# Attention: the value products between the score pair and the maxima pair of each half step

**Profiler page.** How to read it: one execution, slowest core, us unless ns; L and a number is a source line. 1 busy time by engine, 2 the same in 40 slices (tenths; PEclk the granted TensorE clock), 3 DMA queues, 4 the chain that set the end, 5 groups by cost and what they waited for, 6 DMA issues and landing times. The chain is left out here.

```text
span 984.3 us, 17580 instructions
## 1 busy us (share of the span) xinstructions
PE 896.4 (91%) x6772; PEld 617.5 (63%) x6772; DVE 642.0 (65%) x1105; ACT 552.1 (56%) x837; POOL 340.2 (35%) x351
## 2 busy tenths in 40 slices
PE   4279999999898999999779999999989799999997
PEld 3123444444658999999653344444445799999997
DVE  7588989998451111111497778888769579866685
ACT  2138877777243233233324776675657477777883
POOL 7597674000001232231240431011002536766541
PEclk9559999999699999999885999999899999999999
DMA  7779493502459999997773517260002457777875
GB/s 262 171 223 213 120 202 71 97 3 69 163 194 403 379 343 343 343 324 256 161 198 67 135 59 139 90 132 25 2 26 99 132 167 214 229 237 234 276 206 146
DMA packets 58759, 176.03 MB, mean 179 GB/s; under 512 B 8480, under 2 KB 32416, under 8 KB 45952
## 3 DMA queue, kind: packets, MB, share of 16 engines
q1 hardware_dynamic: 42464, 139.26, 47.1%
q0 software_dynamic: 13008, 29.37, 11.0%
q10 hardware_dynamic: 3216, 6.43, 1.8%
HBM read 133.48 MB, written 40.50 MB: 177 GB/s over the span
## 5 line engine op out<-in xcount | busy, mean ns | idle before, releaser
L1124 DVE TENSOR_REDUCE a_neg_row<-ps_ring 128x2 f32<-128x1024 f32 x256 | 307.2, 1220 | 59.4 <-PE ps_ring L833 57.9
L993 ACT ACTIVATE a_probs<-ps_ring 128x1024 f32<-128x1024 f32 x256 | 261.5, 1025 | 107.5 <-PE ps_ring L848 107.2
L867 PE MATMUL ps_out<-a_probs,a_vaug 128*32 128x256 f32 x2048 | 168.7, 403 | 3.1 <-ACT a_out_sb L999 2.2
L833 PE MATMUL ps_ring<-a_ka,a_qa 52*128 52x512 f32 (+1 forms) x512 | 124.3, 487 | 33.0 <-DMA a_ka<-scratch_k_scr 21.0
L848 PE MATMUL ps_ring<-a_qa,a_ka 56*128 56x512 f32 (+1 forms) x512 | 132.7, 515 | 5.7 <-DVE a_neg_row L1124 5.4
L1425 ACT ACTIVATE e_hid<-ps_ring,e_wts 128x128 f32<-128x128 f32 x184 | 52.2, 370 | 116.3 <-PE ps_ring L1513 75.8
L848 PEld LDWEIGHTS ps_ring<-a_qa,a_ka 56*128 56x128 f32 (+1 forms) x512 | 49.4, 189 | 94.8 <-issue 56.8
L833 PEld LDWEIGHTS ps_ring<-a_ka,a_qa 52*128 52x128 f32 (+1 forms) x512 | 53.4, 205 | 65.9 <-ACT a_probs L993 21.3
L867 PEld LDWEIGHTS ps_out<-a_probs,a_vaug 128*32 128x32 f32 x2048 | 41.6, 109 | 81.7 <-issue 75.9
L1513 PEld LDWEIGHTS ps_ring<-e_xst,e_wts 128*128 128x128 f32 x736 | 87.3, 195 | 2.0 <-issue 0.8
L1513 PE MATMUL ps_ring<-e_xst,e_wts 128*128 128x128 f32 x736 | 87.6, 278 | 0.6 <-DVE e_xst L1594 0.6
(11 more groups left out here) (316 smaller groups left out, 1406.1 us busy)
## 6 DMA issues: line engine op xcount, KB each, us to landing
a_probs<-in_w SPq DMA_DIRECT2D x32, 1024.0 KB, 5.4
e_wts<-in_w SPq DMA_DIRECT2D x23, 1156.0 KB, 8.5
e_wts<-in_w SPq DMA_DIRECT2D x23, 1024.0 KB, 7.9
a_qa<-scratch_q_scr SPq DMA_DIRECT2D x28, 384.0 KB, 8.8
a_ka<-scratch_k_scr SPq DMA_DIRECT2D x28, 384.0 KB, 7.4
scratch_q_scr<-a_qst POOLq DMA_DIRECT2D x36, 256.0 KB, 4.1
scratch_k_scr<-a_kst POOLq DMA_DIRECT2D x9, 512.0 KB, 13.6
scratch_q_scr<-a_qst SPq DMA_DIRECT2D x12, 256.0 KB, 3.2
```

The lines of the kernel that those rows point to most:

```text
L833: ins = pe.matmul(to[:, par], qa[rows, b % 2, g, p, qt * P:(qt + 1) * P], ka[rows, b % 2, g, p], start=True, stop=True)
L867: ins = pe.matmul(m.ps_out[VW * h:VW * (h + 1), cols], vaug[:, b % NV, kc, HG * g + h], probs[:, t % 3, h, cols], start=(kc == 0 and half ...
L993: nc.scalar.activation(probs[:, t % 3, 2 * half:2 * half + 2], unit("s", n), ACT.Exp, scale=HD ** -0.5).then_inc(exp_done, 1)
L1124: dve.tensor_reduce(neg_row[:, s % 3, qt, :, p], unit("m", n), AX.X, ALU.max, negate=True).then_inc(mx_read, 1)
```

**Starting point.**

| what | value |
|---|---|
| time, median of 3 runs | 981.71 us (975.98 to 990.45) |
| profiled execution, own time | 986.22 us |
| its span | 984.3 us |
| TensorE (PE) matmul busy | 896.4 us, 91% |
| VectorE (DVE) busy | 642.0 us, 65% |
| ScalarE (ACT) busy | 552.1 us, 56% |
| granted TensorE clock, mean | 0.935 of full |
| from 150 to 200 us: PE, DVE, ACT busy of 50 us | 50.00, 47.09, 39.05 |

**Reference program.**

```python
# layer 0: rotary embedding and a linear position bias on the scores
scores = jnp.einsum('bqhd,bkhd->bhqk', q, k) * scale + bias[None]
attn = jax.nn.softmax(scores, axis=-1)
out = jnp.einsum('bhqk,bkhd->bqhd', attn, v)
...
# layer 1: projections before and after
scores = jnp.einsum('bhqd,bhkd->bhqk', qh, kh) / jnp.sqrt(jnp.float32(D_K))
attn = jax.nn.softmax(scores, axis=-1)
x = jnp.einsum('bhqk,bhkd->bhqd', attn, vh)
...
x = x + _L0_xattn_ref(_layernorm(x, axis=-1), ctx_1024, ctx_1024, 16)
x = x + _L0_ffn_ref(...)
x = x + _L1_xattn_ref(_layernorm(x, axis=-1), ctx_1024, ctx_1024, ...)
x = x + _L1_ffn_ref(...)
```

**Patch.** In each half step TensorE issues the value products of the step before directly after the score pair, and the maxima pair (with the rare transposes of `early`) after them. All instructions, buffers and the order of the ring's units stay.

```diff
                 for t in steps:
                     for half in range(2):
                         scores(2 * t + half)
+                        weigh(t - 1, half)
                         maxima_scores(2 * (t + AHEAD) + half)
                         early(t, half)
-                        weigh(t - 1, half)
                         for job in jobs_at.get((t, half), []):
```

**Outcome.** Slower: a run takes 2.7% more time than it did.

The changed kernel takes 1016.48 us (median of 6 runs, 1004.95 to 1035.86) against 983.75 us before (6 runs): the ratio is 1.0271, 95% interval 1.0217 to 1.0325. The ratio leaves out two of the six changed runs, 1022.40 and 1035.86 us, which lie more than 1.5% above the fastest one, and so it is smaller than the quotient of the medians; 2.71% of 983.75 us are 26.7 us. The profiled execution took 1006.91 us, its span is 1005.1 us, 20.8 us longer than the span before. From the starts of the score pairs, 11.9 us of that lie in the first attention (188.83 to 200.77 us from its first to its last score pair), 8.0 us in the second (227.10 to 235.08 us), and 0.9 us elsewhere.

The account below looks back on a forecast made before the run. The prediction took the three-unit ring's loop over the later maxima pair to bound quiet attention steps; 8 us for the loop plus 6 us for waits on the copy of the sums made +14 us, 996 us, range 982 to 1010 us.

Parts of the forecast that it names:

- What bounds the stretch: Quiet attention half steps: the ring's loop over the later maxima pair, 2.66 us per two halves, against 2.46 us for TensorE/VectorE.
- The strongest way to the other side: Attention steps: VectorE's queued work covers the later maxima pair, steps shrink towards 2.46 us, 8 us back, 973 us.
- the wait for the exponentials: Quiet attention steps: one maxima pair in two waits for ScalarE's exponentials; issued later, this wait mostly goes.
- The loop: Quiet attention steps: maxima pair 0.90 us, VectorE start 0.53 us, reduction 1.23 us; with stall about 2.75 us, 0.14 us over before.
- How many steps: Both attentions: 112 steps with both kinds of pair, 16 us if all quiet; half counted, 8 us.
- The copy of the sums: Once per attention slot: value products wait for ScalarE's copy, now delaying the maxima pair; 0.2 us on 28 slots, 6 us.

**Why the prediction was right in its direction and too small.**

The forecast was 996 us, 982 to 1010 us, with the largest chance on a change within 2%; the kernel became slower as forecast, but by 2.71% and with a median beyond that range.

**The main cause.** With the value products in front of it, each maxima pair (the scores that VectorE reduces to maxima) is issued about 0.6 us later after its score pair (0.89 to 1.01 us instead of 0.33 to 0.39 us). Score and maxima pairs share a ring of three PSUM units, so the score pair (the scores that ScalarE turns into exponentials) two half steps on has to wait for that reduction. The loop from a score pair over value products, maxima pair and reduction to the next score pair became 2.82 us long, where a step of two half steps had taken 2.61 us. This is shown: with the new order in the second half of each step alone, a quiet slot (four steps of the first attention with few other jobs) rose from 11.35 to 11.93 us, as far as with both halves (11.92 us), and the kernel took 1.0267 times the time before against 1.0271. With the reductions cut to half the keys (0.69 instead of 1.22 us), the quiet slot took 11.21 us in the new order against 11.35 us in the old one, and both kernels took 0.9835 times the time before, each within 0.7%.

**What bounds the stretch: right.** The prediction named the ring's loop over the late maxima pair and set aside the sum of TensorE's or VectorE's work (1.23 us per half step each). After the change VectorE waited 84.9 us ahead of its reductions instead of 59.4 us, for equal work.

**The strongest way to the other side: did not come.** It was that VectorE has enough work queued that a late pair never starves it, while the wait for the exponentials goes, at 973 us. That wait does go, but with the reductions cut to half the keys, which take VectorE out of the way, the new order gained 0.14 us per quiet slot on balance; over 28 slots that would be 4 us (an estimate), not the 8 us that were put on it, and at full reductions the loop more than eats it.

**The loop: right in kind, short in size.** The prediction made it 2.66 us plus 0.09 us for a pair that starts after a stall, 2.75 us. Measured were 2.82 us: the handover from the reduction to the score pair, left out, took 0.04 us, the way from the stalled score pair to the value products 0.44 us where the sum had 0.42 us (0.33 + 0.09), and VectorE's start 0.54 us where it had 0.53 us. So the step that had been read lost 0.21 us and not 0.14 us. That this size was short did little harm: the four steps of a quiet slot lost 0.58 us together, 0.145 us each, which by luck is about the 0.14 us of the forecast.

**How many steps: this is the step that failed.** The prediction charged half of 112 steps, 8 us, because steps with transposes or projections would be longer than the loop anyway. The slots did not bear that out. In the quiet slots, from score pair to score pair, three of four steps lost 0.18, 0.14 and 0.20 to 0.22 us; only the fourth, in which the sums are transposed (3.20 us before), was nearly spared, with 0.04 to 0.07 us. The six of them lost 0.58 us each (71.54 - 68.08 us over six); on 28 slots that alone would be 16 us (an estimate). Slots with more jobs differ: two in the second attention became shorter (14.97 to 14.74 us and 14.90 to 14.50 us), but most lost more, up to 1.74 us. The 22 slots of the 28 that ran at the full clock in both profiles lost 16.6 us together, 0.76 us each, so that 28 such slots would lose 21 us (an estimate) where the sum had 8 us. An example is slot 6 of the second attention, which went from 13.30 to 14.86 us. The windows of that slot, before and after:

```profile
610.96:624.26 13.30, 13.28 (x110) 5.90 (x110) 11.53 (x15) 8.72 (x10) 0.00 (x0) 1.00 0.66 183
```

```profile
627.16:642.02 14.86, 14.24 (x110) 6.01 (x109) 11.45 (x15) 8.81 (x10) 0.00 (x0) 1.00 0.56 158
```

Same number of instructions, 1.56 us more, 0.6 us of it idle time of TensorE. With the reductions cut to half the keys this slot took 13.21 us in the old order and 13.69 us in the new one: about 0.5 us is a cost of the order on TensorE around the jobs, and the other 1.1 us hang on the reduction. One way is in the trace after the change: VectorE gets to its other work later, and a projection on TensorE waits for it, which cost TensorE no idle time before.

```profile
629.06 1.13 PE L763 MATMUL ps_misc<-a_wo,a_ctx_t 128*128 128x256 f32 x4 [0.41 <-DVE a_att L1102]
```

So on the whole the jobs did not shield their steps from the loop.

**The copy of the sums: wrong.** The prediction put 0.2 us on each of 28 slots, 6 us, because the value products ask for ScalarE's copy one pair earlier. The profile has 1.6 us of such waits after the change and 2.2 us before, and the new order in the second half of each step alone, where no value product that was moved waits for a copy, lost the whole amount. So 6 of the 14 us forecast came from a term that the runs do not show, and without it the forecast would have been further off.

**What was not in the sum: VectorE's delays reach TensorE, and the clock can fall behind them.** In slot 5 of the first attention (12.82 us before, 15.30 us after) the timeline of the changed kernel reads:

```profile
130.12 2.38 POOL L440 TENSOR_TENSOR a_kst<-a_kf,a_kst 128x1024 fp32r<-128x1024 f32 x1
130.59 1.96 DVE L1130 CAST a_neg_max<-a_neg_row 128x32 fp32r<-128x32 f32 x1
...
133.46 0.30 PE L704 MATMUL ps_misc<-ident,a_neg_max 128*64 128x128 f32 x1 [0.94 <-DVE a_att L1102]
...
134.59 0.51 PE L848 MATMUL ps_ring<-a_qa,a_ka 56*128 56x512 f32 x2 [0.83 <-DVE a_neg_row L1124]
```

A 32-element cast that takes 0.19 us elsewhere (206.90 us in the same trace) took 1.96 us and ended at 132.55 us, just after GpSimd's operation (132.50 us). The Trainium skill, page "SBUF — State Buffer", section "Who interferes with whom", says that a VectorE instruction in a mode with two ports, which a cast can enter, contends with GpSimd for a shared pair of ports: whoever issues first has the pair for the whole instruction, and the other is blocked. The trace agrees with that, by the 1.96 us. In the kernel before, the same cast met a shorter GpSimd operation and took 0.65 us. In both kernels with the new order in one half alone it met the long one again (1.93 and 2.14 us) and the slot took 15.34 and 18.51 us; with the reductions cut to half the keys it took 0.19 us in the old order and 0.56 us in the new one, and the slot 12.79 and 12.04 us.

TensorE then idled 0.94 and 0.83 us, and the granted clock in the windows that follow (the number before the DMA share) was:

```profile
135.00:136.00 1.00, 1.00 (x14) 0.47 (x12) 0.67 (x1) 0.86 (x1) 0.74 (x1) 1.00 0.88 320
136.00:137.00 1.00, 1.00 (x12) 0.20 (x8) 0.86 (x1) 0.74 (x2) 0.00 (x0) 0.57 1.02 383
137.00:138.00 1.00, 1.00 (x8) 0.50 (x4) 0.36 (x1) 1.00 (x2) 0.00 (x0) 0.50 1.06 339
138.00:139.00 1.00, 1.00 (x12) 0.20 (x8) 0.83 (x1) 0.57 (x2) 0.00 (x0) 0.50 1.01 218
139.00:140.00 1.00, 1.00 (x12) 0.31 (x4) 0.39 (x1) 0.62 (x1) 0.00 (x0) 0.72 1.16 342
```

A clock of 0.50 is the lower level, 1.2 GHz; half steps without a job took 1.92 to 1.99 us at it instead of 1.34 to 1.48 us. How much of the 26.7 us such falls carry was not isolated by a run. The kernel before has one too (slot 11 of the second attention, granted clock 0.72, 18.60 us against 15.09 us at the full clock in the changed kernel), and with the new order in the second half alone slots 11 and 12 there ran at 0.64 and 0.61. What is on record points to a part: of the four runs behind the ratio, two took 1004.95 and 1006.91 us at a mean granted clock of 0.936, two 1013.75 and 1019.20 us at 0.921 and 0.920, and the profile before ran at 0.935 and took 986.22 us. So at about the same clock the change cost about 20 us (1005.93 - 986.22), within the forecast range, and the rest of the 26.7 us came with a lower clock. The prediction had nothing for the clock, and why it was lower in some runs stays open.

**What to carry to other kernels.**

In a ring that several producers and readers share, moving work between two writes changes when a unit is filled, and so when it comes free: add up the loop (write, start of the reader, reader, handover, everything that the issuing engine does before it refills the unit) and compare it with the period, before asking which wait the move removes. A reader that is 93% busy (VectorE, 63.59 of 68.08 us in the quiet slots before) has little slack to give. Here one late half of each step cost as much as two (11.93 or 11.95 us per slot against 11.92 us), so a half-way version of the move saved nothing: each late half closed the loop by itself.

**What the runs showed of the hardware beyond expectation.**

A TensorE pair that starts after a stall pushes what follows: from score pair to value products 0.43 to 0.44 us after a wait, 0.32 us without one (201.37 to 201.69 us in the trace after). Halving the elements of a reduction from PSUM took it from 1.22 to 0.69 us: two halves would take 0.16 us more than the whole (2 x 0.69 - 1.22), which is an estimate, from two sizes alone, of a fixed part of each instruction. And the halved reductions alone, in the old order, made the kernel 1.65% faster although the quiet slots of the first attention stayed at 11.35 us. Where that comes from stays open; in the profiles the second attention is 9.6 us shorter (227.10 to 217.46 us), much of it in two slots that had run at a lower granted clock (18.84 to 16.28 us and 18.60 to 13.31 us).
